# First attention of a perceiver block in eight turns of two head pairs, with high and low keys in buffers of their own

## The edit

The 16 steps become 8 turns of two head pairs. High and low keys get a tile each, evicted with all 128 rows at once. The scores of a turn are six matmuls of 64 contraction rows (high x high, high x low, low x high, each for two row halves) into two banks. Weighted values become two matmuls per chunk, each with 64 columns of weights, into the two halves of the output partitions. The order of the units, the places of the checks and the engine of each copy are new. The uniform value row is made from high and low parts.

```diff
-BY_SCALAR = 10
+BY_SCALAR = (8, 10, 12, 14)
-UNITS = [(kind, b, u) for b in range(B) for kind in ("keys", "values") for u in range(DC)]
-BESIDE = {0: [6], 1: [7], **{n: [n + 6] for n in range(2, 10)}}
-SEEN_BESIDE_BY_ACT = {1: (2,), 2: (3,), 3: (4,), 4: (5,), 6: (8,), 7: (9,), 8: (12,), 9: (13,)}
-SEEN_BESIDE_BY_DVE = {0: 0, 6: 6, 8: 10}
+UNITS = [(kind, 0, u) for kind in ("keys", "values") for u in range(DC)]
+UNITS += [("keys", 1, 0), ("keys", 1, 1)] + [("values", 1, u) for u in range(DC)] + [("keys", 1, 2), ("keys", 1, 3)]
+TURNS = B * DC
+BESIDE = {0: (5, 6), 1: (7, 8), 2: (9, 10), 3: (11, 12), 4: (13,), 5: (14,), 6: (15,)}
+SEEN_BESIDE_BY_ACT = {1: (2, 3), 2: (4, 5), 3: (8,), 4: (9,), 6: (12,), 7: (13,)}
+SEEN_BESIDE_BY_DVE = {0: 0, 3: 6, 5: 10}
...
# ScalarE, unit
-                    for e in range(2):
-                        act.activation(keys[b][own(e), 2 * u + e, :], unit_bank(w)[own(e), :], ...)
+                    act.activation(k_highs[b][:, u, :], unit_bank(w)[:], ACT.Identity, bias=bk[:, u:u + 1])
# ScalarE, loop
+            for t in range(TURNS):
+                if 2 * t - 2 in BY_SCALAR:
+                    copy_turned(2 * t - 2)
+                exponentials(2 * t)
+                exponentials(2 * t + 1)
+                units, seen_here = BESIDE.get(t, ()), SEEN_BESIDE_BY_ACT.get(t, ())
+                for k in range(2):
+                    if k < len(units):
+                        unit(units[k])
+                    if k < len(seen_here):
+                        see_rest(seen_here[k])
# VectorE, queries
-                dve.tensor_copy(high_queries(r, r ^ 2), high_queries(r, r).bitcast(F32)).then_inc(q_spread, 1)
# VectorE, loop
+            for t in range(TURNS):
+                maximum(2 * t)
+                maximum(2 * t + 1)
+                for n in (2 * t - 2, 2 * t - 1):
+                    if n >= 0 and n not in BY_SCALAR:
+                        copy_turned(n)
+                clamp(2 * t)
+                clamp(2 * t + 1)
+                for w in BESIDE.get(t, ())[:1]:
+                    unit(w)
+                if t == 0:
                     dve.wait_ge(ctx_high, 2 * CC)
                     low(ctl[1][:], ctx_raw[1][:], cth[1][:], ctx_low)
                     dve.tensor_scalar(ctxmean[:], ctxsum[:], 1.0 / S, None, ALU.mult).then_inc(mean_ready, 1)
+                    dve.wait_ge(mean_ready, 1)
+                    dve.tensor_copy(mean_parts[:, :, 0, :], ctxmean[:]).then_inc(mean_ready, 1)
+                    dve.wait_ge(mean_ready, 2)
+                    low(mean_parts[:, :, 1, :], ctxmean[:], mean_parts[:, :, 0, :], mean_ready)
+                    dve.wait_ge(ident_ready, 2)
+                    dve.tensor_tensor(both_parts[:], ident[0:2 * B, 0:B], ident[0:2 * B, B:2 * B], ALU.add).then_inc(mean_ready, 1)
+                if t in SEEN_BESIDE_BY_DVE:
+                    see_rest(SEEN_BESIDE_BY_DVE[t])
+                if t in (3, 5, 7):
+                    take_outputs((t - 3) // 2)
+                for w in BESIDE.get(t, ())[1:]:
+                    unit(w)
# TensorE
+            def scores(t):
+                b, u = t // DC, t % DC
+                pe.wait_ge(k_low, t + 1)
...
+                else:
+                    pe.wait_ge(exp_done, 2 * t)
+                for k, (q_part, k_part) in enumerate(((q_high, k_highs), (q_high, k_lows), (q_low, k_highs))):
+                    for e in range(2):
+                        mm = pe.matmul(S_ps[e][:], q_part[own(e), u, b, :], k_part[b][own(e), u, :], start=(k == 0), stop=(k == 2))
...
                 for c in range(SC):
-                    pair = vals[b][:, c]...[:, j // 4, j % 4]
-                    mm = pe.matmul(O_ps[g % 2][:, (j % 4) * 2 * VW:(j % 4 + 1) * 2 * VW], probsT[n % 2][:, c * P:(c + 1) * P], pair, ...)
+                    for e in range(2):
+                        head = vals[b][:, c]...[:, j // 4, j % 4, e]
+                        mm = pe.matmul(O_ps[g % 2][own(e), (j % 4) * VW:(j % 4 + 1) * VW], probsT[n % 2][:, c * P + e * Q:c * P + (e + 1) * Q], head, ...)
# TensorE, loop
+            for t in range(TURNS):
+                scores(t)
+                if t >= 1:
+                    turn_probs(2 * t - 2)
+                    turn_probs(2 * t - 1)
+                for w in units[:1]:
+                    unit(w)
+                if t >= 1:
+                    weighted_values(2 * t - 2)
+                    weighted_values(2 * t - 1)
+                for w in units[1:]:
+                    unit(w)
```

More of the change, by code:

```diff
@@ L104, in perceiver @@
         ctxsum, ctxmean, uniform = place("ctxsum", [P, CC, B]), place("ctxmean", [P, CC, B]), place("uniform", [P, DC, B])
+        mean_parts, both_parts = place("mean_parts", [P, CC, 2, B], F32R), place("both_parts", [2 * B, B])
         lowest = place("lowest", [P, 1])
@@ L157, in perceiver @@
         wvh, wvl = early.place("wvh", [P, CC, D], F32R), early.place("wvl", [P, CC, D], F32R)
-        keys = [None, early.place("keys1", [P, PAIRS, S], F32R)]
-        uniform_rows = early.place("uniform_rows", [B, D])
+        k_highs, k_lows = ([None, early.place(f"{n}1", [P, DC, S], F32R)] for n in ("k_highs", "k_lows"))
+        uniform_rows = early.place("uniform_rows", [2 * B, D])
         work_at = keep.at
@@ L164, in perceiver @@
         cross = Arena(nc, work_at, work_to)
-        keys[0] = cross.place("keys0", [P, PAIRS, S], F32R)
+        k_highs[0], k_lows[0] = (cross.place(f"{n}0", [P, DC, S], F32R) for n in ("k_highs", "k_lows"))
         vals = [cross.place(f"vals{b}", [P, SC, HEADS, VW]) for b in range(B)]
@@ L168, in perceiver @@
         at = cross.over("at", [P, DC, B, Q], F32)
-        q_high, q_low = (cross.place(n, [P, PAIRS, B, 2 * Q], F32R) for n in ("q_high", "q_low"))
+        q_high, q_low = (cross.place(n, [P, DC, B, 2 * Q], F32R) for n in ("q_high", "q_low"))
         probs = [cross.place(f"probs{i}", [P, S]) for i in range(2)]
@@ L245, in used_up @@
             kind, b, u = UNITS[w]
-            return (k_low, 2 * (4 * b + u + 1)) if kind == "keys" else (v_ready, 4 * b + u + 1)
+            return (k_low if kind == "keys" else v_ready), 4 * b + u + 1
         def seen(i):
@@ L255, in turned_copied @@
         def turned_copied(n):
-            return (copied_by_dve, n + 1) if n < BY_SCALAR else (copied_by_act, n + 1 - BY_SCALAR)
+            by_act = sum(m <= n for m in BY_SCALAR)
+            return (copied_by_act, by_act) if n in BY_SCALAR else (copied_by_dve, n + 1 - by_act)
         def output_half(i):
@@ L284, in queries, with placed_queries @@
             return qT[32 * r:32 * r + 32].rearrange("p c (b q) -> p c b q", b=B)
[L286 to L296, removed]
+        def placed_queries(t, r):
+            return t[32 * r:32 * r + 32, :, :, (r % 2) * Q:(r % 2 + 1) * Q]
         @block.sync
@@ L421, in unit @@
                 if kind == "keys":
-                    for e in range(2):
-                        act.activation(keys[b][own(e), 2 * u + e, :], unit_bank(w)[own(e), :], ACT.Identity, bias=bk[own(e), u:u + 1]).then_inc(k_high, 1)
+                    act.activation(k_highs[b][:, u, :], unit_bank(w)[:], ACT.Identity, bias=bk[:, u:u + 1]).then_inc(k_high, 1)
                 else:
@@ L464, in _ @@
             for r in range(4):
-                act.copy(high_queries(r, r), queries(r)).then_inc(q_is_high, 1)
+                act.copy(placed_queries(q_high, r), queries(r)).then_inc(q_is_high, 1)
                 if r == 1:
@@ L475, in copy_turned @@
                 act.copy(probsT[n % 2][:], T_ps[n % 2][:]).then_inc(copied_by_act, 1)
[L477 to L486, removed]
+            for t in range(TURNS):
[9 more added lines that the diff above has]
+                        see_rest(seen_here[k])
+            copy_turned(B * PAIRS - 2)
             act.wait_ge(rows_loaded, 4 * DMA)
@@ L613, in unit @@
                 if kind == "keys":
[L614 to L617, removed]
+                    dve.wait_ge(k_high, 4 * b + u + 1)
+                    dve.scalar_tensor_tensor(k_lows[b][:, u, :], unit_bank(w)[:], bk[:, u:u + 1], k_highs[b][:, u, :].bitcast(F32), ALU.add, ALU.subtract).then_inc(k_low, 1)
             def see_rest(i):
@@ L651, in _ @@
                 dve.wait_ge(q_is_high, r + 1)
-                dve.tensor_tensor(low_queries(r), queries(r), high_queries(r, r).bitcast(F32), ALU.subtract).then_inc(q_spread, 1)
-                dve.tensor_copy(high_queries(r, r ^ 2), high_queries(r, r).bitcast(F32)).then_inc(q_spread, 1)
+                dve.tensor_tensor(placed_queries(q_low, r), queries(r), placed_queries(q_high, r).bitcast(F32), ALU.subtract).then_inc(q_spread, 1)
                 if r == 1:
@@ L679, in take_outputs @@
                 dve.wait_ge(pv_ready, 4 * g + 4)
-                o = O_ps[g % 2][:, 0:8 * VW].rearrange("p (j e d) -> p j e d", j=4, e=2)
-                dve.reciprocal(rsum[:], o[:, :, 0, DH]).then_inc(sum_inverted, 1)
+                o = O_ps[g % 2][:, 0:4 * VW].rearrange("p (j d) -> p j d", j=4)
```

(63 more changed lines are left out.)

## What the kernel has to compute

```python
q = (layernorm(x) @ Wq + bq)            # 16 heads of 32
k = (ctx @ Wk + bk);  v = (ctx @ Wv + bv)
attn = clip(q @ k.T * scale, -1e4, 1e4)
attn = softmax(attn)
attn = where(any(isnan(attn)), 1 / Nkv, attn)   # any NaN in any batch of all 16
x = x + (attn @ v) @ Wo + bo
```

## Baseline

| What | Value |
| --- | --- |
| median of 3 runs | 171.17 us |
| profiled execution's own time / its span (slowest core) | 172.04 us / 170.3 us |
| spans of the 8 cores | 162.8 to 170.3 us |
| PE, DVE, ACT busy | 90%, 70%, 55% of the span |
| HBM read | 37.33 MB |
| rest loads | 14 of 896 KB |
| wqkv, wfc, wpj loads | 6, 4 and 4 of 1,024 KB |

### One profiled run, no edit

The page is one execution under the profiler, slowest core; times in us unless marked ns, Lnnn a source line. Parts: engine busy times, 40 slices in busy tenths (PEclk is TensorE's granted clock), DMA queues, the critical chain, the costliest instruction groups (busy, mean ns, idle before and its releaser), DMA issues.

```text
span 170.3 us, 2803 instructions; the slowest of 8 cores (162.8 to 170.3 us)
## 1 busy us (share of the span) xinstructions
PE 152.7 (90%) x1076; PEld 127.5 (75%) x1076; DVE 119.6 (70%) x218; ACT 93.3 (55%) x170; POOL 25.4 (15%) x29
## 2 busy tenths in 40 slices
PE   7399998899999997799999899968999994998793
PEld 7266885688888886477989799934487893887693
DVE  0257879999888987564755255699667599699543
ACT  4357779579998855955410311117793952945200
POOL 8201000000000200000001700004544414700000
PEclk9999999999999999999999999999999998799999
DMA  5799999949999999999979999999995000000001
GB/s 101 159 313 333 306 340 322 332 148 254 266 319 337 325 305 296 303 339 345 327 193 346 270 279 335 335 205 193 329 359 174 18 0 0 4 0 0 0 0 62
DMA packets 9454, 37.76 MB, mean 222 GB/s; under 512 B 929, under 2 KB 2465, under 8 KB 7682
## 3 DMA queue, kind: packets, MB, share of 16 engines
q1 hardware_dynamic: 9442, 37.60, 72.5%
HBM read 37.33 MB, written 0.26 MB: 221 GB/s over the span
## 4 chain that ended last, share of the span: by engine, by line
DMA 35%; PE 19%; DVE 17%; SPq 12%; ACT 11%; issue 4%; ACTq 0%
DMA b_proj_rows<-b_proj_dram 12%; DMA wpj_raw<-wpj_dram 11%; SPq L341 7%; DMA wq<-wq_dram 7%; ACT rest L415 4%; PE banks L1070 4%; DMA rest<-rest_dram 4%; PE banks L1200 4%; DVE wpj L791 3%; ACT keys L423 3%; PE banks L928 2%; PE banks L956 2%; ACT probs L437 2%; PE banks L1177 2%; DVE q_low L652 2%
## 5 line engine op out<-in xcount | busy, mean ns | idle before, releaser
L943 PE MATMUL banks<-ones 128*128 128x128 f32 x108 | 16.3, 308 | 1.0 <-DVE ones L628 1.0
L943 PEld LDWEIGHTS banks<-ones 128*128 128x128 f32 x108 | 15.4, 220 | 1.4 <-DVE ones L628 1.0
L989 PE MATMUL banks<-vals,probsT 128*128 128x66 f32 x128 | 16.2, 268 | 0.0
L989 PEld LDWEIGHTS banks<-vals,probsT 128*128 128x128 f32 x128 | 15.6, 192 | 0.0
L415 ACT ACTIVATE rest<-rest 128x1792 f32<-128x1792 f32 x8 | 13.6, 1703 | 3.5 <-DMA rest<-rest_dram 3.4
L1070 PE MATMUL banks<-xnT,wqkv 128*128 128x128 f32 x128 | 14.8, 277 | 0.7 <-ACT xnT L430 0.7
L1070 PEld LDWEIGHTS banks<-xnT,wqkv 128*128 128x128 f32 x128 | 14.4, 192 | 0.9 <-issue 0.8
L777 DVE TENSOR_REDUCE absmax<-wfc_raw 128x1 f32<-128x2048 f32 x4 | 9.1, 2285 | 7.2 <-DMA wfc_raw<-wfc_dram 7.2
L928 PE MATMUL banks<-cth,wkh 128*128 128x512 f32 x24 | 11.1, 461 | 3.1 <-DVE ctl L608 2.7
L659 DVE TENSOR_REDUCE rawmax<-banks 128x1 f32<-128x512 f32 x16 | 11.0, 690 | 3.4 <-PE banks L971 3.2
L616 DVE SCALAR_TENSOR_TENSOR keys<-banks,col_biases,keys 64x512 fp32r<-64x512 f32 x16 | 12.0, 749 | 2.1 <-ACT keys L423 1.6
(11 more groups left out here) (176 smaller groups left out, 344.3 us busy)
## 6 DMA issues: line engine op xcount, KB each, us to landing
rest<-rest_dram SPq DMA_DIRECT2D x14, 896.0 KB, 15.2
wqkv<-wqkv_dram SPq DMA_DIRECT2D x6, 1024.0 KB, 14.1
wfc_raw<-wfc_dram SPq DMA_DIRECT2D x4, 1024.0 KB, 29.6
wpj_raw<-wpj_dram SPq DMA_DIRECT2D x4, 1024.0 KB, 22.4
wout<-wout_dram SPq DMA_DIRECT2D x1, 2048.0 KB, 37.0
wq<-wq_dram SPq DMA_DIRECT2D x1, 1024.0 KB, 11.9
wo<-wo_dram SPq DMA_DIRECT2D x1, 1024.0 KB, 14.5
ctx_raw<-ctx_dram SPq DMA_DIRECT2D x3, 256.0 KB, 5.6
```

The costliest lines, as they stand in the source:

```text
L943: pe.matmul(bank[:, 0:P], ones[:], ones[:], start=True, stop=True)
L989: mm = pe.matmul(O_ps[g % 2][:, (j % 4) * 2 * VW:(j % 4 + 1) * 2 * VW], probsT[n % 2][:, c * P:(c + 1) * P], pair, start=(c == 0), stop=(c ...
```

## Measured

Run time went up by 1.5%.

The changed kernel takes 174.21 us (median of 4 runs, 173.68 to 174.57) against 171.72 us for the kernel before, beside it on the same chip (170.56, 171.17, 172.27 and 183.18 us). The ratio, which leaves the 183.18 us out, is 1.0147, with a 95% interval of 1.0087 to 1.0208: slower, clear of noise, by 1.5%; as the interval ends at 2.08%, it is not settled that the loss stays inside two per cent. The spans of the eight cores went from 162.8 to 170.3 us to 167.4 to 172.6 us: their mean rose by 4.4 us (165.9 to 170.3 us), the slowest by 2.3 us.

The account below looks back on a forecast made before the run. The prediction took the queue of weight loads to set the end: 171.2 + 4.5 (queue runs dry) + 0.5 (later first check) - 1 (freer tail) = 175.2 us, range 169.6 to 180.5 us.

Parts of the forecast that it names:

- a queue that runs dry: Load queue around the first attention, from turn 5: idle 2 to 3 us a turn in two or three turns, about 4.5 us lost.
- a later first check: First rest check in turn 0 waits for two exponentials and three small new vector steps: 0.5 us lost.
- a freer tail: After the late rest checks of the first attention: the freer tail wins back 1 us.
- The largest chance, 0.50: Whole kernel: slower by over 2% 0.50, within 2% 0.38, faster by over 2% 0.12.
- the load queue and not TensorE sets the end: Around the first attention: queue engines 97 to 99% busy from 39 us; chain ends on wpj's last landing at 135 us.
- turns last 7.5 us with two units and 5 to 6.5 us with one: First attention's turns: estimated lengths, with two maxima, two exponentials and ScalarE checks of 1.7 us in each turn.
- some 2 us were forecast: Start of turn 0: fewer vector steps for queries and whole-tile key evictions start it some 2 us sooner.
- no gain comes to TensorE without overlap of the halves: TensorE's score and value matmuls: at 268 ns for 66 columns the count costs, so no gain without overlap.
- the way to 169.5 us: Other side: halves overlap, turns last 5 us, checks keep pace, half the first hole closes: 169.5 us; no separate chance given.
- The rival reason: Follow-up runs' rival, not in the prediction: TensorE's lower granted clock costs the time, the queue's gap is slack; no chance given.

## Afterwards

### Why the prediction was right, and where a step was off

**The forecast and what came.** A rise of 4.0 us to 175.2 us was forecast: 4.5 us for a queue that runs dry, 0.5 us for a later first check, less 1 us for a freer tail. The time rose by 2.5 us to 174.21 us, the mean span of the cores by 4.4 us. The largest chance, 0.50, was given to a loss of over 2%; the measured ratio is 1.0147.

**The cause.** The time went up because the last check of a rest piece ends 11 us later in the turns (82.0 instead of 70.9 us, on the slowest core). The ring buffers come free by these checks, wqkv is loaded over them, and wfc stands behind wqkv on the one queue: the queue has 3.2 us of idle time from 72 to 88 us instead of 0.5 us, and wfc's last piece comes at 112.3 instead of 107.5 us on average. With only the last three of these checks moved to earlier turns the changed kernel took 170.16 us in its one run with every core at a granted clock of 0.93 or more, against 175.49 us in the one such run without the move and 169.60 us (median) for the kernel before on that chip; the mean spans of all cores at such a clock were 166.2, 169.6 and 165.0 us; with four checks made late in the kernel before, and nothing else, that one took 1.036 times its time. Both directions agree, so this is shown for 3.4 of the 4.6 us; the rest has no shown cause.

**That the load queue and not TensorE sets the end.** Right: TensorE's turn became 0.4 us shorter than two steps, and the time still rose. Which load does it changed: the forecast put the end on the last piece of wpj, as in the slowest core's chain before; in the changed kernel that chain hangs on wfc's last piece (114.9 us), and wpj is not in it.

**That the queue runs dry for 2 to 3 us a turn from turn 5 on, 4.5 us in all.** Right in mechanism, and somewhat large in size: idle time on the queue from 20 to 120 us rose by 4.1 us a core (3.4 to 7.5 us), 2.7 us of it between 72 and 88 us, and moving the three checks back was worth 3.4 us in the mean span, where 4.5 us had been put down. The last check was put at 79 us and came at 81.4 us on average.

**That turns last 7.5 us with two units and 5 to 6.5 us with one.** Right for turns 2 to 6: their scores start at 44.5, 51.8, 59.1, 64.2 and 69.8 us and those of turn 7 at 76.4 us, so they take 7.3 us with two units and 5.1 to 6.6 us with one. Turn 1 was missed: it takes 11.2 us (33.3 to 44.5 us), for its exponentials wait until VectorE has made the first check (34.4 to 36.5 us), the value eviction stands behind them on ScalarE, and TensorE stands still for 2.35 us before the weighted values at 39.7 us. The prediction had no such turn.

**That the first check comes half a microsecond later.** Wrong for the check that was meant, VectorE's: it ended at 36.6 us before and at 36.5 us after. VectorE's first maximum starts 1.5 us sooner (29.1 instead of 30.6 us on core 1; some 2 us were forecast), and that paid for the wait on two exponentials. The hole of 34 to 46 us still grew by 0.4 us, and this growth lies behind 38 us: ScalarE's first check ends at 41.2 instead of 38.2 us on core 1, and the next rest piece is issued only then.

**That no gain comes to TensorE without overlap of the halves, and the forecast without such a gain.** The halves do overlap, so the likely case was wrong. It rested on 268 ns as the price of a value matmul of 66 columns; that is its time in the pipeline, and one started every 101 ns. Measured: 0.91 instead of 1.10 us for the scores of two pairs, 1.05 instead of 1.62 us for their values. Overlap was named as the way to 169.5 us, but alone it did not get there, since turns of 7.3 us with two units do not bring the checks forward.

**That a freer tail wins 1 us back.** Wrong as a mechanism. The second norm starts 0.6 us sooner on average (92.0 against 92.6 us), and then ScalarE waits 15 us for the b_proj rows, which land at 97.9 us on the slowest core instead of 94.5 us. So three terms of the sum were off, 4.5 for 3.4 us, 0.5 us for a check that came no later, and 1 us that was not won back, while about 1 us came that no term names; that they add up to 4.0 us, near the mean's 4.4 us, is in part luck. The slowest core, which the time follows, moved by only 2.3 us. Its trace goes with that: VectorE starts on wpj's last piece at 136.6 instead of 135.1 us, 1.5 us later, where the mean over the cores is 4.0 us later (134.5 instead of 130.5 us). Why the slowest core's loads moved less stays open.

**The clock.** The rival reason is the lower granted clock (0.95 to 0.96 instead of 0.97 to 1.00 on average). It carries little of the loss: with 26 more filler matmuls on TensorE after the second norm the clock stayed at 1.00 through the gap, and the mean span of the cores at a granted clock of 0.93 or more was only 0.4 us lower, 169.2 against 169.6 us (on two chips where the kernel before has 165.1 and 165.0 us). The kernel before with late checks lost 6.5 us of mean span at a clock of 0.97 to 0.99.

### What to carry to other kernels

When a loop is re-blocked, tabulate in microseconds, not in steps, when each buffer is given back to a load queue that sets the end: here twice the block size moved four checks by 5 to 11 us, and moving the last three back was worth 3.4 us in the mean span, while what the faster engine gained did not reach the end. Work with a consumer outside the loop (a release of a buffer) belongs as early as its data allow, and a table that is carried over by halving its indices should be redone against the queue. Before a busier engine is sped up, ask whether the queue's share is near 1.00 behind it: its bytes then have to come first.

### What the runs showed of the hardware

Matmuls of 64 contraction rows on the two row halves overlapped in pairs: six of 512 columns in 0.91 us, where single ones on the whole array start every 0.23 us. With 64 weight columns on the two column halves, 32 instructions of 33 columns took 1.05 us, 33 ns each, where one of 66 columns on the whole array took 101 ns; overlap is the likely reading, not shown by itself.

The granted clock fell without a long rest. On core 1 of the changed kernel TensorE waited 2.35 us before 39.7 us, and the clock was 0.70 from 38 to 42 us and 0.88 from 42 to 46 us: some of that stretch was at the level of 1.2 GHz. The kernel before, which works through the same stretch without a pause, had 1.00 there. It does not happen every time: on core 0 of the kernel with moved checks TensorE also waited 2.35 us there, and 1.00 was granted from 34 to 46 us.
